# Quantised weight pieces of layer 0: halves made before the transpose, and the transpose done by DMA

## The diff under test

The rounded piece is split into its f16 halves in its natural layout (`halves`): the high half by ScalarE, the low half by GpSimd. Then SyncE issues two DMA transposes for each piece, which write the final places in `wgu` and `wd`. The transposes on TensorE, their PSUM, ScalarE's copy out of PSUM and the waits of the scores on it are gone. A rounding buffer now comes free when GpSimd has made the low half, a half's buffer when its DMA transposes have landed. The stage ends only when all of them have landed. The piece prepared in turn p is sent from turn p+7 of SyncE's program, which runs ahead of the other engines with its loads.

```diff
-            self.whole = s.sb("whole", [P, 2, IT, P])
+            self.halves = s.sb("halves", [P, 2, 2, IT * P], F16)
...
-    def keep(self, act, n, place):
-        act.wait_ge(self.turned, n + 1)
-
+    def high(self, act, n):
+
+        act.wait_ge(self.rounded, n + 1)
         if n >= 2:
-            act.wait_ge(self.low_kept, n - 1)
-        for _, at in self.parts(n, 0):
-            ins = self.nc.scalar.copy(self.whole[:, n % 2][at], place[at])
-        ins.then_inc(self.whole_kept, 1)
...
+            act.wait_ge(self.sent[n % 2], 32 * (n // 2))
+        elif self.earlier:
+            act.wait_ge(self.earlier.sent[n], self.earlier.all_sent(n))
+        r, width = self.shape(n)
+        self.nc.scalar.copy(self.half(n, 0), self.rnd[0:r, n % 2, 0:width]).then_inc(self.high_kept, 1)
...
+        self.nc.gpsimd.tensor_tensor(self.half(n, 1), self.rnd[0:r, n % 2, 0:width], self.half(n, 0), ALU.subtract).then_inc(self.low_kept, 1)
...
+    def send(self, sp, n):
+
+        m = self.first + n
+        r, width = self.shape(n)
+        sp.wait_ge(self.low_kept, n + 1)
+        for e in range(2):
+            if m < IT:
+                kept, from_ = self.weights.wgu[:, e, :, :, m * P:m * P + r].rearrange("p m c r -> p (m c) r"), self.halves[0:r, n % 2, e, 0:width]
+            else:
+                kept, from_ = self.weights.wd[:, e, :, (m - IT) * P:(m - IT + 1) * P], self.halves[:, n % 2, e, :]
+            sp.dma_start_transpose(kept, from_).then_inc(self.sent[n % 2], 16)
...
                     if turn > XR:
                         norm.store(sp, x_mid, turn - XR - 1, turn - XR)
+                    if blocks.at(turn - 7) is not None:
+                        blocks.send(sp, blocks.at(turn - 7))
...
+                    if turn <= 4 and blocks.at(NT + turn - 8) is not None:
+                        blocks.send(sp, blocks.at(NT + turn - 8))
+                    if cross_blocks.at(turn - 7) is not None:
+                        cross_blocks.send(sp, cross_blocks.at(turn - 7))
...
                 norm.all_stored(sp, 2 * NT)
+                for b in range(2):
+                    sp.wait_ge(blocks.sent[b], blocks.all_sent(b))
+                    sp.wait_ge(cross_blocks.sent[b], cross_blocks.all_sent(b))
...
-                    if split_piece(t) is not None:
-
-                        if real(t):
-                            pe.wait_ge(centred, t)
-                        if real(t - 1):
-                            pe.wait_ge(pT_ready, t - 1)
-
-                        blocks.turn(pe, split_piece(t), place(), ident)
...
-                        if split_piece(t) is not None:
-                            pe.wait_ge(blocks.whole_kept, split_piece(t) + 1)
                         scores(t + 1)
```

More of the change, by code:

```diff
@@ L220, in shape @@
         return (tile_rows(m), 2 * D) if m < IT else (P, INTER)
[L222 to L230, removed]
 class BlockPieces:
@@ L238, with __init__ @@
     STEPS = 6
-    NAME = "blocks"
-    def __init__(self, nc, s, weights, first, turns, earlier=None):
+    def __init__(self, nc, s, name, weights, first, turns, earlier=None):
+        self.NAME = name
         self.nc, self.weights, self.first, self.turns, self.earlier = nc, weights, first, turns, earlier
@@ L253, in __init__ @@
         else:
-            self.nat, self.rnd, self.whole = earlier.nat, earlier.rnd, earlier.whole
+            self.nat, self.rnd, self.halves = earlier.nat, earlier.rnd, earlier.halves
             self.big, self.scale, self.scale_out, self.inv = earlier.big, earlier.scale, earlier.scale_out, earlier.inv
@@ L259, in __init__ @@
         self.rounded = s.sem(f"{self.NAME}_blocks_rounded")
-        self.turned = s.sem(f"{self.NAME}_blocks_turned")
-        self.whole_kept = s.sem(f"{self.NAME}_whole_kept")
+        self.sent = [s.sem(f"{self.NAME}_sent{b}") for b in range(2)]
         self.high_kept = s.sem(f"{self.NAME}_high_kept")
@@ L270, in shape @@
         return self.weights.shape(self.first + n)
-    def parts(self, n, e):
-        return self.weights.parts(self.first + n, e)
     def load(self, sp, n):
@@ L323, in steps_of @@
         if n >= 2:
-            dve.wait_ge(self.turned, n - 1)
+            dve.wait_ge(self.low_kept, n - 1)
+        elif self.earlier:
+            dve.wait_ge(self.earlier.low_kept, len(self.earlier.turns))
         self.nc.vector.tensor_tensor(self.blocks(self.rnd, n), self.blocks(self.nat, n),
@@ L341, in scaled @@
                                      ).then_inc(self.rounded, 1)
[L343 to L359, removed]
@@ L361, in keep, with half @@
-    def keep(self, act, n, place):
-        act.wait_ge(self.turned, n + 1)
-        if n >= 2:
-            act.wait_ge(self.low_kept, n - 1)
-        for _, at in self.parts(n, 0):
-            ins = self.nc.scalar.copy(self.whole[:, n % 2][at], place[at])
-        ins.then_inc(self.whole_kept, 1)
[L370 to L373, removed]
+    def half(self, n, e):
+        r, width = self.shape(n)
+        return self.halves[0:r, n % 2, e, 0:width]
@@ L375, in low, with padded @@
+    def padded(self):
+        return self.halves[:, :, :, INTER:IT * P]
+    def high(self, act, n):
+        act.wait_ge(self.rounded, n + 1)
+        if n >= 2:
+            act.wait_ge(self.sent[n % 2], 32 * (n // 2))
+        elif self.earlier:
+            act.wait_ge(self.earlier.sent[n], self.earlier.all_sent(n))
+        r, width = self.shape(n)
+        self.nc.scalar.copy(self.half(n, 0), self.rnd[0:r, n % 2, 0:width]).then_inc(self.high_kept, 1)
     def low(self, pool, n):
         pool.wait_ge(self.high_kept, n + 1)
-        for (kept, at), (high, _) in zip(self.parts(n, 1), self.parts(n, 0)):
-            ins = self.nc.gpsimd.tensor_tensor(kept, self.whole[:, n % 2][at], high, ALU.subtract)
@@ L379, in low @@
[L379 to L393, removed]
-        r, width = self.shape(n)
[L395 to L420, removed]
@@ new lines, in low, with all_sent @@
+        r, width = self.shape(n)
+        self.nc.gpsimd.tensor_tensor(self.half(n, 1), self.rnd[0:r, n % 2, 0:width], self.half(n, 0), ALU.subtract).then_inc(self.low_kept, 1)
+    def all_sent(self, b):
+        return 32 * len(range(b, len(self.turns), 2))
+    def send(self, sp, n):
+        m = self.first + n
+        r, width = self.shape(n)
+        sp.wait_ge(self.low_kept, n + 1)
[5 more added lines that the diff above has]
+            sp.dma_start_transpose(kept, from_).then_inc(self.sent[n % 2], 16)
@@ L558, in __init__ @@
             self.order += [(what, t + ahead) for what, ahead in self.USES if self.real(t + ahead)]
-            if self.turned_piece(t) is not None:
-                self.order += [("block", blocks.banks_until(self.turned_piece(t)) + j) for j in range(blocks.banks(self.turned_piece(t)))]
         self.emptied = {"q": (self.q_ready, 1, 0), "k": (self.k_ready, 1, 0), "v": (self.v_ready, 1, 0),
-                        "va": (self.vT_ready, 2, -1), "vb": (self.vT_ready, 2, 0), "y": (norm.y_ready, 1, NT),
-                        "block": (blocks.whole_kept, 1, 1)}
+                        "va": (self.vT_ready, 2, -1), "vb": (self.vT_ready, 2, 0), "y": (norm.y_ready, 1, NT)}
     def real(self, turn):
         return 1 <= turn <= NT
-    def turned_piece(self, t):
-        return self.blocks.at(t - 2)
     def ct(self, turn):
@@ L649, in attentions0 @@
         norm = Norm(nc, s, copies=2)
-        blocks = BlockPieces(nc, s, weights, 0, block_turns)
-        cross_blocks = BlockPiecesInBanks(nc, s, weights, len(block_turns), cross_block_turns, blocks)
+        blocks = BlockPieces(nc, s, "blocks", weights, 0, block_turns)
+        cross_blocks = BlockPieces(nc, s, "cross_blocks", weights, len(block_turns), cross_block_turns, blocks)
         ps_r = s.ps("ps_r", [P, 2, DC, P])
@@ L727, in prepared @@
             return blocks.at(t)
[L729 to L733, removed]
         with s.block() as block:
@@ L789, in _ @@
                     norm.store(sp, x_mid if done <= NT else x_out, (done - 1) % NT, done)
+                    if turn <= 4 and blocks.at(NT + turn - 8) is not None:
+                        blocks.send(sp, blocks.at(NT + turn - 8))
+                    if cross_blocks.at(turn - 7) is not None:
+                        cross_blocks.send(sp, cross_blocks.at(turn - 7))
                 for turn in range(NT - XR + 1, NT + 1):
                     norm.store(sp, x_out, turn - 1, NT + turn)
+                    if cross_blocks.at(turn + XR - 7) is not None:
+                        cross_blocks.send(sp, cross_blocks.at(turn + XR - 7))
                 for n in range(norm.copies):
@@ L1052, in _ @@
                         cross_attend(t - 1, 1, 1)
[L1053 to L1059, removed]
                 xq.turn_ends(pe, cross.all_ends(), ident)
@@ L1188, in _ @@
                         norm.normed_on_scalar(act, t - 2)
-                    if split_piece(t) is not None:
-                        blocks.keep(act, split_piece(t), place())
```

(24 more changed lines are left out.)

## The program it belongs to

```python
def block_qdq_weight(w, block=32, bits=4):
    out_f, in_f = w.shape
    wb = w.reshape(out_f, in_f // block, block)
    qmax = 2 ** (bits - 1) - 1
    scale = jnp.maximum(jnp.max(jnp.abs(wb), axis=-1, keepdims=True) / qmax, 1e-12)
    wq = jnp.clip(jnp.round(wb / scale), -qmax - 1, qmax) * scale
    return _ste(w, wq.reshape(out_f, in_f))
...
x = _layernorm(x + _L0_attn_ref(x, ...))           # 32 heads of 16, causal, sequences of 64
x = _layernorm(x + _L0_xattn_ref(x, ctx_4096, ...))  # 8 heads of 8, window of 16
x = _layernorm(x + _L0_ffn_ref(x, w_gate, w_up, w_down))
...
wg, wu, wd = (block_qdq_weight(w) for w in (w_gate, w_up, w_down))  # (1376, 512) twice, (512, 1376)
up = act_qdq(jnp.einsum('bsh,ih->bsi', xq, wu))
```

## The kernel as it stood

| | before |
|---|---|
| device time, median of 3 runs | 1300.58 us (1290.72 to 1371.35) |
| span of the profiled execution (slowest core) | 1297.4 us |
| spans of the 8 cores | 1273.4 to 1297.4 us |
| TensorE (PE) busy | 1071.7 us, 83% |
| VectorE (DVE) busy | 989.5 us, 76% |
| ScalarE (ACT) busy | 655.7 us, 51% |
| GpSimd (POOL) busy | 381.7 us, 29% |
| DMA moved | 98.50 MB, mean 76 GB/s |

### Its profile

One profiled execution on the slowest core, in us unless ns is written; L12 is line 12 of the kernel. 1 busy time (PEld: TensorE's weight loads), 2 busy tenths in 40 slices (PEclk: granted clock), 3 DMA queues, 4 the chain that ended last, 5 costly groups with the idle time before them and its releaser, 6 DMA issues. The chain is left out here.

```text
span 1297.4 us, 34332 instructions; the slowest of 8 cores (1273.4 to 1297.4 us)
## 1 busy us (share of the span) xinstructions
PE 1071.7 (83%) x14970; PEld 677.4 (52%) x14970; DVE 989.5 (76%) x1465; ACT 655.7 (51%) x964; POOL 381.7 (29%) x301
## 2 busy tenths in 40 slices
PE   5789999988999889993899999976628997956577
PEld 3456666655666666662444444434415665624464
DVE  3998888846788788875776479989973696979764
ACT  2555555565565566542222279879932553423221
POOL 1465555532324433442000022214620011114420
PEclk9898888888889899876799999996758997977589
DMA  6111111130122211101210033262428368411100
GB/s 150 50 51 50 51 50 34 49 101 19 48 74 67 74 58 44 37 19 50 58 41 9 1 106 96 93 185 97 154 58 240 101 200 224 136 27 53 53 11 17
DMA packets 55441, 98.50 MB, mean 76 GB/s; under 512 B 14492, under 2 KB 17660, under 8 KB 53916
## 3 DMA queue, kind: packets, MB, share of 16 engines
q1 hardware_dynamic: 55292, 96.31, 25.3%
HBM read 75.58 MB, written 20.71 MB: 74 GB/s over the span
## 5 line engine op out<-in xcount | busy, mean ns | idle before, releaser
L1836 PE MATMUL f0g_ps_w<-f0x_xqT,f0u_wgu 128*128 128x512 f16 (+1 forms) x1056 | 233.3, 381 | 6.1 <-ACT f0g_up L1898 4.7
L1836 PEld LDWEIGHTS f0g_ps_w<-f0x_xqT,f0u_wgu 128*128 128x128 f16 (+1 forms) x1056 | 105.6, 101 | 129.1 <-ACT f0g_up L1898 7.7
L1457 POOL TENSOR_TENSOR a_pr<-a_pr,a_cross_rs 128x1024 f32<-128x1024 f32 x32 | 60.5, 1910 | 152.2 <-DVE a_cross_rs L1322 152.2
L2115 POOL TENSOR_SCALAR f_inner<-f0g_gate_count,f0g_gate_par 128x512 f32<-128x512 uint16 (+1 forms) x44 | 33.7, 767 | 216.0 <-ACT f0g_gate_count L1888 216.0
L1154 ACT ACTIVATE a_pr<-a_sc 128x1024 f32<-128x1024 f32 x32 | 33.8, 1058 | 108.2 <-DVE a_sc L1312 108.0
L941 PEld LDWEIGHTS a_ps_s<-a_kp,a_full 32*64 32x64 f32 x4096 | 73.6, 148 | 26.4 <-issue 26.2
L941 PE MATMUL a_ps_s<-a_kp,a_full 32*64 32x32 f32 x4096 | 78.6, 231 | 8.6 <-issue 8.6
L825 PE MATMUL a_ps_qkv<-a_w_all,f0w_wd 128*128 128x256 f16 (+1 forms) x384 | 79.6, 368 | 7.1 <-DVE f0w_wd L57 7.1
L1308 DVE TENSOR_REDUCE a_cross_mx<-a_ps_s 128x32 f32<-128x1024 f32 x32 | 39.1, 1222 | 45.7 <-PE a_ps_s L941 45.6
L1877 ACT ACTIVATE f_inner<-f0g_ps_w 128x512 f32<-128x512 f32 (+1 forms) x44 | 26.2, 597 | 90.9 <-PE f0g_ps_w L1836 90.9
L2001 DVE TENSOR_REDUCE f0g_gate_ends<-f_inner 128x1 f32<-128x512 f32 (+1 forms) x44 | 30.1, 684 | 46.0 <-ACT f_inner L1877 45.8
(11 more groups left out here) (338 smaller groups left out, 2688.1 us busy)
## 6 DMA issues: line engine op xcount, KB each, us to landing
up_scratch<-f0g_up SPq DMA_DIRECT2D x40, 256.0 KB, 2.8
f0x_xqT<-up_scratch SPq DMA_DIRECT2D x10, 1024.0 KB, 4.8
x_after<-a_xn SPq DMA_DIRECT2D x32, 256.0 KB, 2.2
h_stage<-in_latent_q SPq DMA_DIRECT2D x8, 1024.0 KB, 9.0
h_stage<-in_latent_o SPq DMA_DIRECT2D x8, 1024.0 KB, 8.5
a_xt<-in_x SPq DMA_DIRECT2D x16, 256.0 KB, 3.5
a_xt<-x_after SPq DMA_DIRECT2D x16, 256.0 KB, 2.8
f0u_xg<-x_after SPq DMA_DIRECT2D x16, 256.0 KB, 2.9
```

What stands on the lines that cost most here:

```text
L1457: nc.gpsimd.tensor_tensor(part, part, cross.per_row(cross.rs, g).unsqueeze(2).broadcast_to([P, 2 * cross.SLOTS, cross.SPAN]), ALU.mult).th ...
L1836: mm = pe.matmul(ps_w[0:r, bank, :], wgu[:, a, m, c, it * P:it * P + r], xqT[:, g, b, c, :], start=(c, a, b) == products[0], stop=(c, a, b ...
```

## Forecast, written ahead of the run

TensorE was taken to set the pace in layer 0's two attentions, VectorE close behind. From 1300.6 us, 17 us saved and 1 us added gave about 1284 us, range 1262 to 1320 us.

## Measured

The kernel now needs 1.1% more time.

| | before | after |
|---|---|---|
| device time, median of 4 runs each | 1299.84 us (1290.72 to 1371.35) | 1314.38 us (1309.13 to 1385.24) |
| ratio after / before | | 1.0109, 95% interval 1.0063 to 1.0156 |
| span of the profiled execution | 1297.4 us | 1307.3 us |
| TensorE busy, matmul instructions | 1071.7 us, 14970 | 1072.2 us, 14838 |
| ScalarE busy | 655.7 us | 640.5 us |

The kernel is 1.1% slower, about 14 us; the two profiled executions differ by 9.9 us. (The highest runs are executions with the lower clock on one die; the ratios leave such runs out.) TensorE has 132 transposes fewer and yet is as long busy as before.

What follows compares the result with a forecast made beforehand.

Steps and rivals of the forecast that it cites:

- The price of a DMA transpose: SyncE's queue: 30 DMA transposes of 192 to 344 KB, each at up to three times a plain load's 3.2 us.
- TensorE's saved work is saved time: Layer 0's two attentions: at most 26 us to be had, about two thirds taken, 17 us.
- the rows stay hidden: Both attentions: rows load several turns ahead; a piece's two transposes take 20 us of the 27 or more in two turns.
- TensorE's saved 9.5 us in cross attention: Cross attention: 68 transposes go, paced by weight loads of 140 ns, freeing 9.5 us of TensorE time.
- stops of TensorE's sequencer: Self-attention: stops of 6.3 us ahead of the 64 transposes go with them.
- 38.48 of 40 busy us as the bound: Self-attention: TensorE sets the pace, busy 38.48 of 40 us at clock 0.81, VectorE behind at 35.21 us.
- 16.4 us there: Self-attention: 10.1 us of TensorE time for 64 transposes, plus 6.3 us of sequencer stops, would go.
- the 4.2 us for GpSimd's product: Start of the stage: one wait of 4.2 us for a rounded piece perhaps goes too; nothing was counted for it.
- The strongest counter-case: DMA transpose over 13 us per half, rows late, TensorE waits 2 to 3 us in some 15 pieces: about 1335 us.
- The end of the stage: End of cross attention: 1 to 2 us show where the last piece leaves.

## Looking back

### Why the prediction was wrong

Forecast were 1284 us, 16 us less; it came to 1314.38 us, 1.1% more. The price of a DMA transpose was right; that TensorE's saved work is saved time was wrong in both stages, and so was that the rows stay hidden. The main cause is that TensorE's granted clock fell in cross attention once its 68 transposes there were gone.

- **Main cause of the outcome: the clock of TensorE in cross attention.** The step that failed took TensorE's saved 9.5 us in cross attention as time, to be had at about two thirds. These 68 transposes were also work that kept TensorE's clock up. Without them the time lost to the clock (one minus the granted clock, times the stretch) rose from 28.7 to 38.2 us over 13 turns (a turn is the work for 128 rows), turns of 17.5 us at full clock became turns of over 20 us at 0.83, and cross attention took 12.8 us longer with its end. With 68 transposes of the identity given back to TensorE, read by nobody, the same kernel went from 1.0109 to 0.9990 of the time before and lost 24.0 us to the clock. The Trainium skill, "TensorE: Matmul & The Clock Gate", section What's actually happening, says that "the default state is throttled, and activity releases the throttle"; the trace agrees, with 1.00 to 0.50 behind a stop of 1.08 us, and with a useless 9.2 us of work that pays for itself. How much of this goes through the work itself and how much through the order of the PSUM banks that came back with it is open: 18 idle transposes at the same places, 4.7 us of work, gave 1.0061.
- **A second part: stops of TensorE's sequencer**, which the prediction had only as a saving. In the same 13 turns they grew from 12.5 to 19.3 us. The cause was not found.
- **Self-attention is not paced by TensorE, and its stops were misread.** The prediction read 38.48 of 40 busy us as the bound and counted 16.4 us there, 10.1 us of work and 6.3 us of sequencer stops. The 6.3 us are idle time ahead of weight loads, and 4.7 us of them are the same wait as the 4.2 us for GpSimd's product. The matmuls of all 132 transposes, by themselves, waited only for this (core 4 before):

```profile
its engine sat idle before it (us, times) until:
  POOL a_rnd L340: 4.2, 1
  ACT a_whole L416: 0.8, 4
```

  Cores that were granted different clocks show what TensorE's speed is worth. Before the change, from the first to the last maximum of self-attention, core 4 took 233.8 us at a mean clock of 0.84 and core 7 228.6 us at 0.93: 2% for 11% of clock. TensorE was busy 38.48 us because it ran slowly, and core 7 shows VectorE ahead of it:

```profile
core 7: us, PE busy (x) PEld busy (x) DVE busy (x) ACT busy (x) POOL busy (x), PEclk, DMA share, GB/s
140.00:180.00 40.00, 35.67 (x455) 23.42 (x456) 36.64 (x44) 24.32 (x36) 23.30 (x19) 1.00 0.19 51
```

  The change gave 3.1 us there, and part of that came from fewer cores at the low clock (two in place of four).
- **"Rows are loaded several turns ahead, so they stay hidden" failed in self-attention.** TensorE's wait for the input rows grew from 1.1 to 14.5 us, and so took most of the work and waits that the change had removed. The loads were issued about when they had been: the one behind the longest wait, 7.2 us on core 7, was issued at 38.1 us (38.9 us before), behind a load that waits for VectorE and before any DMA transpose. Before the change the row had landed 0.2 us ahead of its use.
- **The DMA transposes** were allowed up to three times the 3.2 us of a plain load, and landed in 3.7 us. The strongest counter-case had rows late because a DMA transpose takes over 13 us; the rows were waited for, but not by that way, and it is not what made the kernel slower than before: that loss lies in cross attention, and with the 14 transposes of cross attention taken out (zeros written in their place) the kernel stayed at 1.0123.
- **The end of the stage** was given 1 to 2 us. It grew by 1.5 us to 42.5, but not through the last transposes: without the DMA transposes of cross attention it is 42.9 us, with them and the 68 idle transposes on TensorE 40.8 us.
- **Net in the stage, an estimate.** Of the 68 transposes 57 lie in the 13 turns, so 8.0 us of them off, 9.5 us more lost to the clock, 6.8 us more of the sequencer's stops and 1.4 us less of other waits make +6.9 us; 7.6 us were measured in these turns.

### What to carry to other kernels

Before work is taken off TensorE, read the granted clock turn by turn: where it swings between 1.00 and 0.50, that work may be what keeps it at 1.00, and to take it off may cost more than it saves (here 9.5 us of work went and cross attention grew by 12.8 us). Ask also what the engine will wait for next: a load that lands just in time for a slow engine is late for a faster one (here 1.1 us of waits for rows became 14.5). A high busy share at a low clock is no proof of a bound; compare cores of the same execution that were granted different clocks and see what the stage gains. Whether work that was taken off had held the clock up is tested cheaply by giving the engine idle work in its place.

### What was not expected of the hardware

- Stops of about 1 us of TensorE's sequencer, with no engine to blame, come some 15 times before the change and 19 times after it in 13 turns of cross attention, made up of short f32 matmuls (256 score and 256 attend matmuls a turn), and a single one can be followed by half clock for 3 to 7 us and more. Not every one is: before the change one of 0.93 us at 477 us of core 4 left the clock at 1.00. Why the sequencer stops and why stops grew from 12.5 to 19.3 us was not found; neither the DMA transposes (18.4 us without them) nor the idle work (17.2 us with 68) accounts for them.
- In self-attention the clock stood on some cores at a steady 0.81, in every microsecond looked at, between the two levels of cross attention. Before, four cores had it and four had 0.95 to 0.98; it cost 5 us of 230.
- A DMA transpose of 128x1024 f16 moves as fast as a plain load but in many small packets: the queue of the kernel has 34240 packets more for 30 transposes (89532 for 55292).
